# The store of the last batch but one: eight DMAs of 1 to 7 and 100 lines in place of four by chunk

### What does this kernel compute?

```python
scores = jnp.einsum('brd,bfd->brf', H_real, H_fake)    # x (64, 512, 512), ctx (64, 77, 512)
weights = jax.nn.softmax(scores, axis=-1)
context = jnp.einsum('brf,bfd->brd', weights, H_fake)
return H_real + context
```

### What does the change do?

SyncE waits until all four chunks of batch 62 are added, and then issues eight DMAs, each for a range of its lines: 1, 2, 3, 4, 5, 6, 7 and 100 lines, with 8 KB in a line. Batch 63 is stored by chunk as before, from the same queue, behind them. The closing waits count the new number of stores.

```diff
+PIECES = [(n * (n - 1) // 2, n * (n + 1) // 2) for n in range(1, 8)] + [(28, 128)]
...
+            def store_by_lines(b):
+
+                sp.wait_ge(chunk_added, b.index * C + C)
+                for first, end in PIECES:
+                    lines = slice(first, end)
+                    sp.dma_start(outT[b.index, lines], x_sb[b.slot][lines]).then_inc(stored[b.slot], DMA)
...
-            for t in range(B - 2, B):
-                store_by_chunk(Batch(0, t))
+            store_by_lines(Batch(0, B - 2))
+            store_by_chunk(Batch(0, B - 1))
 
             for s in range(UNROLL):
-                by_chunk = s in ((B - 2) % UNROLL, (B - 1) % UNROLL)
-                stores = len(range(s, B, UNROLL)) + (C - 1 if by_chunk else 0)
+                more = {(B - 2) % UNROLL: len(PIECES) - 1, (B - 1) % UNROLL: C - 1}
+                stores = len(range(s, B, UNROLL)) + more.get(s, 0)
                 sp.wait_ge(stored[s], stores * DMA)
```

### Where does the old version spend its time?

One profiled execution on the slowest core, in us unless ns is written; L12 is line 12 of the kernel. 1 busy time (PEld: TensorE's weight loads), 2 busy tenths in 40 slices (PEclk: granted clock), 3 DMA queues, 4 the chain that ended last, 5 costly groups with the idle time before them and its releaser, 6 DMA issues.

```text
span 361.8 us, 13785 instructions
## 1 busy us (share of the span) xinstructions
PE 339.5 (94%) x5132; PEld 294.1 (81%) x5132; DVE 277.4 (77%) x519; ACT 267.7 (74%) x833; POOL 116.7 (32%) x262
## 2 busy tenths in 40 slices
PE   8799999999999999999999999999999989989971
PEld 6688888888888888888888888788788877878850
DVE  1388888888888788888788887877878768786782
ACT  1787778778877887788778777867768767686760
POOL 1432343234323432443244324234233242332410
PEclk9999999999999999999999999999999999999997
DMA  8999999999999999999999999999999999999467
GB/s 263 425 410 423 423 426 420 422 429 425 429 423 429 428 424 431 425 429 424 429 424 431 424 429 422 431 425 425 416 422 419 401 403 392 403 400 383 180 253 203
DMA packets 22958, 144.90 MB, mean 400 GB/s; under 512 B 2208, under 2 KB 6432, under 8 KB 6944
## 3 DMA queue, kind: packets, MB, share of 16 engines
q1 hardware_dynamic: 14016, 79.70, 54.3%
q10 hardware_dynamic: 8928, 65.02, 42.8%
HBM read 77.59 MB, written 67.11 MB: 400 GB/s over the span
## 4 chain that ended last, share of the span: by engine, by line
PE 57%; DMA 34%; ACT 4%; DVE 2%; issue 1%; SPq 1%; ACTq 0%; DVEq 0%
PE scores L262 26%; DMA outT<-xc_sb 20%; PE context L295 19%; DMA xc_sb<-xcT 14%; PE pT_ps L282 7%; PE ctx_ps L272 4%; ACT exps L353 2%; ACT pT L318 2%; DVE xc_sb L383 1%; DVE pT L388 1%; SPq L161 0%; ACT ctx L318 0%; DVEq L77 0%; ACTq L77 0%; SPq L158 0%
## 5 line engine op out<-in xcount | busy, mean ns | idle before, releaser
L318 ACT ACTIVATE pT<-pT_ps 96x512 fp32r<-96x512 f32 (+2 forms) x192 | 113.3, 590 | 72.7 <-PE pT_ps L282 70.4
L383 DVE TENSOR_TENSOR xc_sb<-context,xc_sb 128x512 f32<-128x512 f32 x256 | 164.5, 685 | 0.1
L262 PE MATMUL scores<-xc_sb 128*64 128x77 f32 x4096 | 152.3, 231 | 9.4 <-DMA xc_sb<-xcT 9.4
L262 PEld LDWEIGHTS scores<-xc_sb 128*64 128x64 f32 x4096 | 142.3, 136 | 22.0 <-DMA xc_sb<-xcT 15.1
L219 POOL TENSOR_TENSOR probs<-exps,inv_sum 128x308 f32<-128x308 f32 (+1 forms) x128 | 73.5, 596 | 228.7 <-DVE inv_sum L416 141.1
L295 PE MATMUL context<-pT,ctx 128*128 128x512 f32 x512 | 134.1, 404 | 0.8 <-issue 0.8
L295 PEld LDWEIGHTS context<-pT,ctx 128*128 128x128 f32 x512 | 91.4, 189 | 17.8 <-issue 1.2
L353 ACT ACTIVATE exps<-scores,neg_max 128x77 f32<-128x77 f32 x256 | 78.1, 317 | 7.5 <-DVE neg_max L408 7.5
L408 DVE TENSOR_REDUCE neg_max<-scores 128x4 f32<-128x308 f32 x64 | 30.6, 478 | 67.0 <-PE scores L262 67.0
L318 ACT ACTIVATE ctx<-ctx_ps 128x512 fp32r<-128x512 f32 (+1 forms) x128 | 75.6, 591 | 2.3
L353 ACT ACTIVATION_READ_ACCUMULATOR exps<-scores,neg_max 128x1 f32 x256 | 51.3, 201 | 0.0
(11 more groups left out here) (11 smaller groups left out, 3.9 us busy)
## 6 DMA issues: line engine op xcount, KB each, us to landing
xc_sb<-xcT SPq DMA_DIRECT2D x63, 1184.0 KB, 14.5
outT<-xc_sb ACTq DMA_DIRECT2D x62, 1024.0 KB, 18.9
outT<-xc_sb SPq DMA_DIRECT2D x8, 256.0 KB, 3.7
xc_sb<-xcT SPq DMA_DIRECT2D x4, 256.0 KB, 3.6
xc_sb<-xcT SPq DMA_DIRECT2D x1, 160.0 KB, 2.4
```

Source lines behind the costliest of these rows:

```text
L262: last = nc.tensor.matmul(tiles(scores[b.parity])[h, t, :], x_sb[b.slot][:, t, c, h], ctxT_sb[b.slot][:, c, :], start=(c == 0), stop=(c == ...
L318: return nc.scalar.activation(out, in_, ACT.Copy)
L383: nc.vector.tensor_tensor(x, context[c][:].rearrange("p (t r) -> p t r", t=T), x, ALU.add).then_inc(chunk_added, 1)
```

### How fast was the old version?

| what | value |
|---|---|
| time, median of 3 runs | 361.76 us (361.75 to 365.01) |
| profiled execution: its own time | 363.69 us |
| profiled execution: its span | 361.8 us |
| TensorE busy (matmul) | 339.5 us, 94% |
| VectorE, ScalarE busy | 277.4 us, 267.7 us |
| DMA over the span | 144.90 MB, 400 GB/s |
| stores by chunk (SyncE's queue) | 8 DMAs of 256 KB, median 3.7 us from issue to landing |
| stores of a whole batch (ScalarE's queue) | 62 DMAs of 1024 KB, median 18.9 us |

### What was expected?

The prediction took the DMA engines as the limit at the end: batch complete at 352.9, plus 2.4 (short issues), 0.8 (data delay), 3.3 (large piece), 3.6 (last batch) and 2.3 (closing) makes 365.3 us, range 363.2 to 367.8.

### Did it help?

New time over old: 1.0116, so slower.

| | before | with the change |
|---|---|---|
| time, median | 362.15 us (4 runs, 361.75 to 365.01) | 366.97 us (4 runs, 365.94 to 367.14) |
| ratio | | 1.0116, 95% interval 1.0077 to 1.0156 |
| span of the profiled execution | 361.8 us | 364.1 us |
| end of VectorE's last addition | 355.24 us | 352.72 us |
| from there to the end (the "tail") | 6.6 us | 11.4 us |

The change made the kernel 1.2% slower by the ratio; the medians lie 4.8 us apart, which is 1.3%. (The kernel before has one run more here than ahead of the prediction, which moves its median from 361.76 to 362.15 us.) The spans of the two profiled executions differ by only 2.3 us, because the last addition of the second happened to end 2.5 us earlier, in work that the change leaves alone. So the length that the change owns is the tail: it grew by 4.8 us, as much as the medians.

The account below looks back on a forecast made before the run.

Parts of the forecast that it names:

- uneven sharing: Store of 100 lines: divides equally over at most ten engines, ten lines each, with the engines carrying the short stores among them.
- ten lines each: 3.3 us: Large piece of batch 62: its 100 whole lines on ten engines at 24.6 GB/s each need 3.3 us, ending at 359.4.
- 0.8 + 3.3 us: Large piece from its issue at 355.3: 0.8 us until its data show at 356.1, then 3.3 us for its lines.
- The next term: Last batch's chunks: queue behind the large piece on the same engines, 1.05 MB at 292 GB/s, 3.6 us, to 363.0.
- The closing 2.3 us: Program end: comes 2.3 us after transfers end, as before, which makes 365.3 us.
- The hold-up of SyncE: SyncE's chunk issues: held up once before, 1.66 us; no gain expected there, since the engines are the limit now.
- The issue of the short pieces: SyncE ahead of the large piece: seven short stores at 343 ns each need 2.4 us, so it is issued at 355.3.
- The late start: Batch 62's stores: nothing leaves before 352.9 us, where four chunk stores were under way during the last batch's additions before.
- the strongest case against a slowdown: Batch 62's stores: short issues about 0.1 us, large piece on all 16 engines, whole lines win back 0.9 us; end 362.3 us.

### Why the prediction came out as it did

The forecast was 365.3 us, 3.5 us more than before, with a slowdown of over 1% as the likeliest case. The kernel took 366.97 us against 362.15 us, 4.8 us more; the ratio of the runs is 1.2%, with an interval from 0.8 to 1.6%. The mechanism was right for the large piece, but two terms missed by 3.3 us one way and by 2.0 us the other, so that the sum came as near as it did is partly luck. Below, the "tail" is the time from the end of VectorE's last addition to the end of the program: 6.6 us before, 11.4 us with the change.

**The main cause of the slowdown is uneven sharing.** The store of 100 lines ran on ten of the sixteen DMA engines and those of n = 1 to 7 lines on n engines of the same ten. The 128 lines of 8 KB thus fell to ten engines, 12.8 each in the mean, where an even share is 8. This was forecast for the large piece. The packet count (38 completion packets, 1+2+3+4+5+6+7+10, where one whole store has 16) and the ten engines carrying lines from 354.5 to 357.5 us, at no time more, show it; as short pieces were still under way when the large one began, they were on the same ten. That every piece starts at the same engine, which would give the busiest 17 lines, is inferred. The ends of the engines do not prove it: after 357.5 us they run out of lines one after the other, until one alone carries the last three to 360.17 us, but with pieces of 28 and 100 lines, where ten engines would have 12 lines each, their last lines ended between about 359.0 and 360.9 us too. An engine that began late, since it was still storing batch 61 until 352.94 us, may be the last one. The Trainium skill ("DMA: Bandwidth & Descriptors", section on why a DMA increments its semaphore by 16) has the rule that the engine count is the largest number up to 16 that divides the lines; the counts of this case agree in every run, 14 + 10 for 28 and 100 lines too. The price of the uneven sharing was measured by cutting the same 128 lines into eight pieces of 16, with the same start and the same number of issues: 363.66 us and a tail of 8.5 us, against 366.97 us and 11.4 us. The interval of its ratio to before (1.0007 to 1.0065) does not touch that of the change (1.0077 to 1.0156).

**The term that was mis-sized is the large piece: "ten lines each: 3.3 us".** The forecast took the rate of a whole store, 24.6 GB/s for an engine, and let the last line end 6.5 us after the last batch but one was complete (359.4 - 352.9 in the times of the trace before). It ended 9.8 us after (360.17 - 350.33 in the trace with the change). From the large piece's issue at 352.90 us it took 7.3 us, where 0.8 + 3.3 us had been put down. Two things were left out, as far as the packets' records tell. The lines got slower when only some engines carried them and they lay near each other: a line took 433 ns in the mean and up to 875 ns, against 311 ns in the whole stores of before. And the short pieces had not drained when the large one came, since their lines too took up to 0.87 us. What the engine that was late from batch 61 added to this can't be told from the records.

Lines that lie near each other slow one another: in the changed kernel one line alone took 312 ns and two neighbours 619 and 647 ns. In a kernel with eight pieces of 16 neighbouring lines, 15 lines of the first piece took 867 to 1,218 ns, and with every eighth line in a piece 339 to 621 ns. The Trainium skill ("SBUF — State Buffer", section "Door 1: The DMA port swizzle") says that four neighbouring partitions lie on one DMA port, and that in each half of the 128 partitions those 32 apart lie on the same one. By that rule sixteen neighbours share four ports, four lines each, which with the 312 ns of a line alone is an estimate of 1.25 us; every eighth line makes two lines a port, an estimate of 0.62 us. The traces are near both: 867 to 1,218 ns, and 659 ns at most over all eight pieces. With pieces of 16 and 112 lines the first 15 lines took 1,036 to 1,495 ns, partly above the estimate. The neighbours lie next to each other in DRAM too, and no run tells the two sides apart.

**The next term was off the other way, and nearly cancelled it.** The last batch was put down with 3.6 us behind the large piece. In the changed kernel the engines without lines moved its packets meanwhile, and between the last line at 360.17 us and the end of the bulk of the packets at 362.3 us there were 2.1 us. The closing 2.3 us were 1.8 us. Together these two terms were 2.0 us too long, against 3.3 us that the lines were put too short, which leaves the 1.3 us by which the tail (11.4 us) passed the forecast's. That was 10.1 us, from the last addition at 355.24 us in the trace before to an end at 365.3 us.

**The hold-up of SyncE was put at nothing.** Before, one issue of a chunk had taken 1.66 us in place of 0.66 us, and the forecast expected no gain or loss there ("I expect no gain there"). With the change three chunk issues were held up, for 2.35, 2.29 and 1.79 us, and the last chunk was not issued until 360.6 us, so the engines ran nearly dry (92 GB/s from 360.5 to 361.0 us). With the last batch issued from ScalarE's queue all four chunks were issued by 2.3 us after the last addition, in place of 7.9 us, and the tail was 10.0 us in place of 11.4. That is no clean price of the hold-up: the chunks' packets now went ahead of the large piece's lines, which ended a microsecond later after the last addition than with the change, and the timed ratios (1.0100 and 1.0116) can't be told apart. So most of the loss is there without the hold-up, and what the hold-up adds is open. It goes with engines that are behind: with eight even pieces the longest chunk issue was 0.84 us. The one long issue before (353.56 to 355.22 us) ended 0.3 us after the engine that was late with batch 61 was done (354.93 us). Even sharing alone does not rule it out, since with pieces of 16 and 112 lines one chunk issue took 2.71 us.

**The issue of the short pieces was right in size.** The seven were put down with 2.4 us, and they took 2.55 us (350.35 to 352.90). The late start was right in kind: the chunks of the batch, stored as before but only once all were added, took 362.76 us, 0.1% over before with an interval around 1. And the strongest case against a slowdown rested on short issues of 0.1 us and on a large piece spread over 16 engines, with an end at 362.3 us. By the forecast's own terms the seven short issues add 0.7 us, which that sum leaves out: 363.0 us. With all 128 lines in one DMA the kernel took 360.75 us, 0.3% faster than before. So whole lines on all engines do win back the late start, as that case had it, and by more than it had put down.

### What carries over to other kernels?

If a transfer is cut, cut it so that every piece divides evenly over all the DMA engines, and count the lines of the busiest engine over all pieces: the sum of bytes says nothing of the end. Where a batch is complete and its lines are long, try one DMA of all partitions first; here every cut of it into groups of lines cost 1.6 us in tail or more. When an issue takes two microseconds in place of 0.66, look at the engines behind the queue before you look at the queue.

### What did the runs show that was not expected?

- Lines of neighbouring partitions slow one another when they are stored at once: one line alone 312 ns, two neighbours 619 and 647 ns, about 1 us each for 15 of 16 neighbours, 339 to 621 ns for as many lines eight apart.
- One DMA engine lags behind the others at the end of the steady part. In the changed kernel the store of batch 61 ended on fifteen engines by 348.75 us, and the sixteenth went on alone with its lines until 352.9 us, at 16 to 33 GB/s in the stretches up to 351 us. In the kernel before one engine lagged in the same way from 351.25 to 354.9 us, and for the last microsecond before 360.9 us again only one engine moved packets. With all 128 lines in one DMA the lag sets the last line: fifteen engines end theirs by 353.5 us, while one was busy with batch 61 until 352.16 us, and eight lines of 309 ns from there end at 354.6 us, where the last line ends (354.61 us). Which engine it is, and whether it is the same each time, can't be read from the records, and its reason stays open.
- Two even pieces, of 16 and 112 lines, cost as much time as eight of 16 (ratios of 1.0041 and 1.0036 to before). The number of issues ahead of the last batch is not what matters most here.
